# One VectorE operation for the sum of a shared expert's unit, in place of one per tile

**Profile.** How to read it: one execution, slowest core, us unless ns; L and a number is a source line. 1 busy time by engine, 2 the same in 40 slices (tenths; PEclk the granted TensorE clock), 3 DMA queues, 4 the chain that set the end, 5 groups by cost and what they waited for, 6 DMA issues and landing times. The chain is left out here.

```text
span 1297.7 us, 23877 instructions
## 1 busy us (share of the span) xinstructions
PE 1081.5 (83%) x7186; PEld 459.7 (35%) x7186; DVE 1074.1 (83%) x1505; ACT 841.6 (65%) x1653; POOL 312.3 (24%) x325
## 2 busy tenths in 40 slices
PE   6864768988697499999999999999999988746884
PEld 1334547766554022222222222222222212424564
DVE  3798799756767889999898998989989989467987
ACT  2314657866544088888787887878878878443543
POOL 3864685516264300000000000000000000014440
PEclk9985689998777589999899998999999989967997
DMA  8500012435334200111001010101101140100002
GB/s 284 177 1 18 21 38 83 139 99 136 81 92 150 62 18 24 32 26 26 26 24 30 24 30 21 29 24 26 29 22 32 34 102 10 37 3 1 1 1 65
DMA packets 79982, 67.38 MB, mean 52 GB/s; under 512 B 12272, under 2 KB 66576, under 8 KB 79888
## 3 DMA queue, kind: packets, MB, share of 16 engines
q1 hardware_dynamic: 75216, 57.68, 15.6%
q0 software_dynamic: 4096, 8.40, 2.4%
q10 hardware_dynamic: 576, 0.20, 0.1%
HBM read 37.10 MB, written 28.87 MB: 51 GB/s over the span
## 5 line engine op out<-in xcount | busy, mean ns | idle before, releaser
L2204 DVE TENSOR_REDUCE at_peak<-at_score_ps 128x2 f32<-128x1024 f32 x512 | 603.4, 1220 | 58.2 <-PE at_score_ps L2054 53.4
L2145 ACT ACTIVATE at_weights<-at_key_ps 128x512 f32<-128x512 f32 x1024 | 532.5, 604 | 116.3 <-PE at_key_ps L2077 105.6
L2077 PE MATMUL at_key_ps<-queries,keys 50*128 50x512 bf16 x1024 | 315.9, 391 | 36.5 <-ACT at_weights L2145 27.9
L2054 PE MATMUL at_score_ps<-keys,queries 48*128 48x512 bf16 x1024 | 266.2, 402 | 20.9 <-DVE at_peak L2204 13.3
L2090 PE MATMUL at_out_ps<-at_weights,at_values 128*32 128x512 f32 x2048 | 280.3, 620 | 0.7 <-ACT at_weights L2145 0.7
L2077 PEld LDWEIGHTS at_key_ps<-queries,keys 50*128 50x128 bf16 x1024 | 78.2, 95 | 376.4 <-ACT at_weights L2145 340.2
L2020 POOL TENSOR_TENSOR at_level<-at_top,at_unit 128x16 bf16<-128x16 f32 x32 | 7.1, 222 | 391.2 <-DVE at_top L2195 391.2
L2054 PEld LDWEIGHTS at_score_ps<-keys,queries 48*128 48x128 bf16 x1024 | 57.5, 95 | 102.1 <-DVE at_peak L2204 84.8
L1022 POOL DMA_INDIRECT expert_rows<-ex_h_pack,ex_slot_row x64 | 75.1, 1173 | 32.2 <-issue 18.9
L2011 POOL COPY at_values<-vals 128x128 f32 (+1 forms) x32 | 9.2, 289 | 235.7 <-PE at_out_ps L2090 235.7
L2090 PEld LDWEIGHTS at_out_ps<-at_weights,at_values 128*32 128x32 f32 x2048 | 40.7, 109 | 61.3 <-issue 57.3
(11 more groups left out here) (341 smaller groups left out, 1735.9 us busy)
## 6 DMA issues: line engine op xcount, KB each, us to landing
keys<-k_terms SPq DMA_DIRECT2D x192, 32.0 KB
queries<-q_terms SPq DMA_DIRECT2D x192, 32.0 KB
expert_rows<-moe_blank SPq DMA_DIRECT2D x2, 2944.0 KB, 16.9
expert_sums<-ex_sums SPq DMA_DIRECT2D x46, 128.0 KB
ex_rows<-expert_rows SPq DMA_DIRECT2D x22, 256.0 KB, 3.5
heads_out<-at_out_sb SPq DMA_DIRECT2D x128, 32.0 KB, 1.6
q_terms<-hd_terms SPq DMA_DIRECT2D x8, 384.0 KB, 2.9
k_terms<-hd_terms SPq DMA_DIRECT2D x8, 384.0 KB, 3.5
```

Of the source, the lines that this page charges most:

```text
L2054: mm = pe.matmul(score_ps[half][:, hh, :], queries[at:at + STACK, slot, qt * P:(qt + 1) * P], keys[at:at + STACK, slot, half * CHUNK:(half ...
L2077: pe.matmul(key_ps[at % BANKS][:, :], keys[lines, slot, kt * P:(kt + 1) * P], queries[lines, slot, half * CHUNK:(half + 1) * CHUNK], start ...
L2145: sc.activation(weights[:, kt % 2, hh, half * CHUNK:(half + 1) * CHUNK], key_ps[at % BANKS][:, :], ACT.Exp).then_inc(tile_used, 1)
L2204: dve.tensor_reduce(peak[:, slot, half, :, qt:qt + 1], score_ps[half][:, :, :], AX.X, ALU.max).then_inc(peak_done, 1)
```

**Old kernel.**

| | before |
|---|---|
| median time of 3 runs | 1301.55 us |
| time of the profiled execution | 1299.55 us |
| its span in the trace | 1297.7 us |
| mean granted TensorE clock, share of full | 0.896 |
| busy: TensorE / VectorE / ScalarE / GpSimd | 1081.5 / 1074.1 / 841.6 / 312.3 us |
| 160 to 222 us (the sums lie here): TensorE / VectorE / ScalarE busy, of 62 us | 47.84 / 59.29 / 37.93 us |
| granted clock there | 0.87 |
| 222 to 260 us: TensorE / VectorE / ScalarE busy, of 38 us | 34.61 / 30.06 / 31.46 us |

**Reference program.**

```python
def _L0_ffn_ref(x, router_w, rms_w, w1, w2, rms_w_s, w1_s, w2_s):     # 4096 tokens, D 128, hidden 256
    gates = softmax(xf @ router_w)                                     # 14 routed experts, top 2 taken
    top_v, top_i = top_k(gates, 2)
    masked = ...                                                       # the two gates, made to sum to 1
    routed_out = einsum('end,ne->nd', vmap(_ffn)(rms_w, w1, w2), masked)
    shared = vmap(_ffn)(rms_w_s, w1_s, w2_s).sum(0)                    # 2 shared experts, every token
    return routed_out + shared

def _ffn(xn, rw, W1, W2):
    h = xn * rsqrt(mean(xn * xn) + RMS_EPS) * rw
    return silu(h @ W1) @ W2

x = _layernorm(x + _L0_ffn_ref(x, ...))
```

**Patch.** The sum of a dense unit was four operations, one for each tile of 128 tokens; it becomes one over the chunk's four tiles, with the same operands and the same scalar. The condition for its start and the semaphore it raises are the same. Nothing else of the kernel is touched.

```diff
             def add_dense(u):
                 i, c = divmod(plan[u][0], CHUNKS)
                 e = ORDER[i]
                 if i > 0:
                     dve.wait_ge(added, CHUNKS * (i - 1) + c + 1)
                 dve.wait_ge(down_done, u + 1)
-                for t in range(TPC):
-                    tile = TPC * c + t
-                    last = dve.scalar_tensor_tensor(
-                        out=act[:, tile, :], in0=down_ps[u % 2][:, t, :], scalar=moe.down_inverse[:, e:e + 1],
-                        in1=act[:, tile, :], op0=ALU.mult, op1=ALU.add)
-                last.then_inc(added, 1)
+                tokens = act[:, TPC * c:TPC * (c + 1), :].rearrange("p t c -> p (t c)")
+                dve.scalar_tensor_tensor(out=tokens, in0=down_ps[u % 2][:, :, :].rearrange("p t c -> p (t c)"),
+                                         scalar=moe.down_inverse[:, e:e + 1], in1=tokens,
+                                         op0=ALU.mult, op1=ALU.add).then_inc(added, 1)
```

**After the run.** New time over old: 0.9952, so close to no change.

| | before | after |
|---|---|---|
| median, 20 runs each | 1300.70 us | 1295.95 us |
| lowest to highest | 1296.02 to 1313.35 us | 1289.80 to 1301.05 us |
| time of the profiled execution | 1299.55 us | 1299.38 us |
| its span | 1297.7 us | 1297.5 us |
| mean granted clock in it | 0.896 | 0.892 |

The ratio of the runs is 0.9952, with a 95% interval of 0.9932 to 0.9972: the kernel is faster by 0.48% or 6.2 us of 1300.7 (3.6 to 8.8 us); by the medians it is 4.75 us. The two profiled executions happen to be as long as each other, so both the gain and what took it back have to be looked for inside them.

The account below looks back on a forecast made before the run. VectorE was taken to bound the stretch up to about 195 us, then TensorE. Six sums gave 2.2 us, ten perhaps 1 us, capped at 2.5: 1301.55 - 2.5 = 1299.0 us, range 1295.0 to 1303.0 us.

Parts of the forecast that it names:

- the bound: Between 160 and 222 us, VectorE, busy 59.3 of 62 us, bounds the stretch up to about 195 us.
- the price of a sum: On VectorE, one sum falls from 1.03 to an estimated 0.67 us, 0.37 us less each, 5.9 us in all sixteen.
- the step that says the ten sums behind 189 us give perhaps 1 us: Behind TensorE's last long wait, ending at 189.4 us, TensorE sets the pace, so ten sums leave perhaps 1 us.
- the cap of 2.5 us from the routed rows: Routed rows, loaded from 200.45 us and turned at 207.17, let TensorE reach them only some 2.5 us earlier.
- what is gained here passes through to the end: Behind the sums, pairs go at TensorE's and ScalarE's pace and next stages follow in order, so the 2.5 us stays.
- The other side: In this stage and the next, TensorE's lower clock takes back 2.5 us and some 2 more, ending at 1303.5 us.

**Why the prediction was wrong in its size.**

The measured cause of the outcome is VectorE's time: it bounds the dense units of the experts' stage from the first sum to the last, and the change takes 5.9 us of work from it there. The stretch meant is the one from the low part of the first unit to that of the third pair, 71.27 us before and 64.40 after; "work" is this stretch less VectorE's idle time in it. When an operation of 0.37 us for which nobody waits was put behind each merged sum, the stretch was 69.84 us and VectorE's work in it within 0.3 us of the old one (69.26 against 69.52 us). That kernel took 1299.64 us, a ratio of 0.9981 (0.9957 to 1.0005); without the operation the ratio is 0.9952 (0.9932 to 0.9972). These intervals overlap, so it is the stretch that shows the cause, and the totals agree with it. About 1 us of the 6.9 is idle time of VectorE that went as well; whether that comes from the change is open.

**Right: the bound.** The prediction took VectorE as the bound where the sums are, by its 59.3 us of 62. The Trainium skill says in "Perfetto Trace Analysis", under "Identifying Performance Opportunities", that the engine with the highest occupancy in a regime is the one to improve. The trace agrees with that rule: VectorE was busy 59.3 of 62 us, ahead of TensorE (47.8, and its weight loads 36.2) and ScalarE (37.9), and 5.9 us less work of it went with a stretch 6.9 us shorter.

**Right: the price of a sum.** It was forecast as 1.03 us down to 0.67, from a line with 0.13 us fixed and 1.05 ns an element. Measured: 0.66 us, and with each sum cut into sixteen operations of 32 elements 2.53 us a sum where the line gives 2.6. The Trainium skill states in "Vector Engine (DVE) Microarchitecture Reference", section 5.2, 1.0417 ns a column and about 75 ns an instruction. The slope agrees with this trace; the fixed part is higher here (0.158 - 32 x 1.05 ns = 0.124 us), and by 75 ns the saving would be estimated at 3 x 0.075 = 0.23 us a sum, where 0.37 us was measured.

**Wrong: the step that says the ten sums behind 189 us give perhaps 1 us, as TensorE sets the pace there.** With only these ten in one operation the stretch became 3.7 us shorter, and with only the first six 3.0 us. The step took one idle piece of VectorE, 1.75 us at 195 us, for a change of the bound. But behind that piece VectorE ran without a listed wait until 228.8 us, as its timeline before shows:

```profile
200.73 1.28 DVE L1310 SCALAR_TENSOR_TENSOR ex_hidden_lo<-ex_hidden,moe_scales,ex_hidden_hi 128x1024 f16<-128x1024 f32 x1
...
202.97 1.27 DVE L1310 SCALAR_TENSOR_TENSOR ex_hidden_lo<-ex_hidden,moe_scales,ex_hidden_hi 128x1024 f16<-128x1024 f32 x1
...
207.22 1.28 DVE L1310 SCALAR_TENSOR_TENSOR ex_hidden_lo<-ex_hidden,moe_scales,ex_hidden_hi 128x1024 f16<-128x1024 f32 x1
...
229.76 0.42 DVE L1343 COPY ex_rows_ch<-ex_rank_ps 128x512 f16<-128x512 f16 x1 [0.93 <-PE ex_rank_ps L1106]
```

The rounds there carry pieces of the routing and copies of rows beside the low part and the sum. A plain round of VectorE is 2.24 us (200.73 to 202.97), under the 2.64 us in which two units of ScalarE follow each other (200.35 to 202.99); but its rounds with routing are 3.68 us (197.05 to 200.73) and 4.25 us (202.97 to 207.22), and over these three rounds, 10.17 us where 3 x 2.64 is 7.9, VectorE is the slower. The short waits of TensorE, 0.25 to 0.8 us, were read as all that was left to win. They aren't: VectorE, which had no idle time there, gave back each microsecond taken from it (3.61 us less work and 3.70 us less stretch with the ten), though few waits named it. The limit was further off: with sums of only 64 of the 512 elements VectorE had 13.0 us less work and 4.99 us of idle time, and the stretch became 9.8 us shorter.

**Wrong: the cap of 2.5 us from the routed rows.** It was argued that TensorE could meet the first rows only 2.5 us earlier, because their loads were issued at 200.45 us and take about 4. It met them 5.1 us earlier, at 202.06 in place of 207.17 us, with no wait. The cap held two things fixed that weren't: the turn needed only 3.2 us behind the issue, where about 4 had been taken, and the issue itself moved from 200.45 to 198.82 us. So this limit didn't bind.

**Right, in kind: what is gained here passes through to the end.** With each sum cut into sixteen operations the stretch grew by 22.0 us and the kernel by 23.7 us (ratio 1.0198, 1.0151 to 1.0246). In the changed kernel the low part of the last pair still comes 6.4 us earlier, counted from the first unit.

**The other side did not come.** A lower clock in this stage and the next was named as the way to 1303.5 us. From 160 to 222 us the clock rose, 0.87 to 0.92. From 222 to 345 us, the rest of the pairs, it was 0.90 where it had been 0.93. Further on it was lower in the one profiled execution of after: 0.67 against 0.70 from the last pair to the first maximum of the sequence attention, which took 85.6 us in place of 81.7, and 0.89 against 1.00 at the end of that attention, 31.1 us in place of 28.5. In these two places its execution lost 6.5 us of what it had gained, so its span is only 0.2 us under that of before. But the timed runs of the changed kernel show no lower clock, a mean of 0.896 over 20 against 0.894 over 35 of before, and over them the gain is there.

The sum as it should have been: 16 x 0.37 = 5.9 us, so 1301.55 - 5.9 = 1295.6 us. The measured gain by the ratio, 6.2 us (3.6 to 8.8), agrees with it; the 2.5 us of the prediction lie outside it, although the median of 1295.95 us is inside the range given.

**What to carry to other kernels.**

Ask of a stretch for how long the bounding engine runs without idle time, and count every saving up to the last such round; one idle piece between two full runs doesn't end the bound, here it took at most its own length out of the sum (with each sum in eight operations 7.76 us more work and 6.01 us more stretch, 1.75 us apart). Count the extra work that some rounds carry, and not the plain round alone. Many short operations on adjacent tiles with the same scalar are worth merging where VectorE is full: here 0.12 us for each operation saved; the Trainium skill recommends in "VectorE: DVE Perf Modes", under "The TRN2 errata", tiles of 512 elements or more, so that a latency paid for each instruction weighs less, and the move from 128 to 512 agrees, 0.37 us a sum.

**What was not expected of the hardware.**

The total of this kernel follows the mean granted clock of TensorE closely. Over 35 runs of the kernel before, 0.01 of clock goes with 9 us. Among the ten runs of the kernel with the last ten sums merged, the one at 0.883 took 1310.80 us and the one at 0.898 took 1295.67 us. A gain of 0.3% is lost in that scatter in ten runs, while the stretch of one trace shows it to a few tenths of a microsecond.

VectorE's idle time between 190 and 200 us was 1.75 us before and 1.66, 1.18, 0.78 and 0.58 us in the kernels with the last ten sums merged, the first six, all sixteen, and all sixteen with the time put back, with a clock of 0.73 from 190 to 200 us before and of 0.92, 1.00, 1.00 and 0.90 in them. Whether the earlier release or the clock alone does this, some 1 us of the 6.9, stays open: there is one trace of each, and the pieces do not follow the clock in order.

The writing of the first half's routed rows to DRAM by GpSimd was taken as independent of the sums. Its last operation ended 49.0 us behind the start of the first unit's low part before, 47.8 us after, 46.4 us with each sum in sixteen operations and 43.2 us with sums of 64 of 512 elements. It shifts with what VectorE does, but not in the order of VectorE's load, and no run here says why.
